# ScalarE writes the high halves of the normed rows and zeroes the stacking matrices, rows are made from an SBUF copy of the sums, high products come first, and activation tables are loaded ahead

## What was changed

- Norm: ScalarE writes hT_hi from PSUM (both halves m) and then hT from the same PSUM; VectorE's cast is dropped and only the subtraction is left.
- ScalarE copies the sum in bank AV to x_sb after the statistics (sum_kept), and VectorE makes the rows of norms 1 and 2 from that copy.
- The four zeroings of the stacker move from GpSimd (memset in the first MLP) to ScalarE (Copy with scale 0, one before the sum of norm 2 is kept and three after, when GpSimd has finished the low weights that read the ring slot).
- Logits of the first group of a layer: the high products of both row blocks come before the low ones. fc1 of the first EARLY blocks: all high products for both m, then the low ones; EARLY is 3 instead of 2.
- WARM_TURN, the filler matmuls after a norm's transposes in an MLP, is 3 instead of 5.
- A dummy Gelu stands ahead of the first MLP and the dummy Exp directly behind its gelus.

```diff
@@ -82,14 +82,14 @@
 TURNS = [("h", 0), ("kv", 0), ("kv", 1), ("kv", 2), ("p", 0), ("kv", 3), ("p", 1), ("kv", 4), ("p", 2), ("p", 3), ("kv", 5),
          ("h", 1), ("kv", 6), ("p", 4), ("p", 5), ("p", 7), ("h", 2)]
 FC1_PASSES = [(0, 0), (1, 0), (0, 1)]
-AHEAD, EARLY = 4, 2
+AHEAD, EARLY = 4, 3
 W_HIGH_AFTER = (2, 3, 4, 5)
 SECOND_BEFORE = {3: 1, 4: 2, 5: 3}
 SECOND_AFTER = {2: 0, 5: 4, 6: 5, 7: 6}
 VALUES = {4: (0, (0,)), 5: (0, (1, 2)), 6: (1, (0, 1)), 7: (1, (2,))}
 WARM_UP = 16
 WARM_FOLD = 2
-WARM_NORM, WARM_TURN = (5, 8), 5
+WARM_NORM, WARM_TURN = (5, 8), 3
 
 
 CONSTS = {}
@@ -426,8 +426,6 @@
                                   ).then_inc(sem("single_rows"), 1)
 
             pool.wait_ge(sem("single_rows"), 3)
-            for kind in range(4):
-                nc.gpsimd.memset(stacker[:, kind].bitcast(F32), 0.0).then_inc(sem("stacker_zero"), 1)
             pool.wait_ge(sem("stacker_zero"), 4)
             for j, halves in enumerate(PRODUCTS):
                 for side, half in enumerate(halves):
@@ -537,17 +535,25 @@
                 pe.wait_ge(sem("wkl_done"), g + 1)
                 pe.wait_ge(sem("bqkl_done"), g + 1)
                 wait(pe, "sub_done", g)
-                for qt in range(QT):
+                def high(qt):
                     rows = slice(qt * P, (qt + 1) * P)
                     for n, w in enumerate((WK_hi, WK_lo)):
                         for m in range(DC):
                             mm(ps[:, LOG + qt, 0:GC], hT_hi[:, m, rows], w[:, g % NG, m, :], n == 0 and m == 0, False)
                     for b in (bqk_hi, bqk_lo):
                         mm(ps[:, LOG + qt, 0:GC], ones_r[:], b[:, g % NG, :], False, False)
+
+                def low(qt):
                     pe.wait_ge(sem("hTl_done"), DC * (g // NG + 1))
                     for m in range(DC):
-                        ins = mm(ps[:, LOG + qt, 0:GC], hT_lo[:, m, rows], WK_hi[:, g % NG, m, :], False, m == DC - 1)
-                ins.then_inc(sem("logit_mm"), 1)
+                        ins = mm(ps[:, LOG + qt, 0:GC], hT_lo[:, m, qt * P:(qt + 1) * P], WK_hi[:, g % NG, m, :], False, m == DC - 1)
+                    return ins
+
+                if g % NG == 0:
+                    high(0); high(1); low(0)
+                else:
+                    high(0); low(0); high(1)
+                low(1).then_inc(sem("logit_mm"), 1)
 
             def Ft(g):
 
@@ -662,8 +668,8 @@
                             ins.then_inc(sem("fc2_mm"), 1)
 
 
-                for m in range(DC):
-                    for passes in (FC1_PASSES[:2], FC1_PASSES[2:]):
+                for passes in (FC1_PASSES[:2], FC1_PASSES[2:]):
+                    for m in range(DC):
                         for f in range(EARLY):
                             fc1(f, m, passes)
                 for f in range(EARLY, FC + AHEAD):
@@ -921,10 +927,20 @@
             def turned_norm(n):
                 act.wait_ge(sem("h_mm"), n + 1)
                 first = CONSTS["norm"][0] + n * 2 * DC
-                for m in range(DC):
-                    ins = A_(hT[:, m, :], ps[:, TURN, m * Q:(m + 1) * Q], ACT.Identity,
-                             scale=consts[:, first + m:first + m + 1], bias=consts[:, first + DC + m:first + DC + m + 1])
-                    ins.then_inc(sem("hT_done"), 1)
+                for dst, made in ((hT_hi, "hTh_done"), (hT, "hT_done")):
+                    for m in range(DC):
+                        A_(dst[:, m, :], ps[:, TURN, m * Q:(m + 1) * Q], ACT.Identity, scale=consts[:, first + m:first + m + 1],
+                           bias=consts[:, first + DC + m:first + DC + m + 1]).then_inc(sem(made), 1)
+
+            def stacker_zeros(kind):
+
+                A_(stacker[:, kind].rearrange("p i r -> p (i r)"), ones[:, 0:1].broadcast_to([P, PM * P]), ACT.Copy, scale=0.0
+                   ).then_inc(sem("stacker_zero"), 1)
+
+            def sum_kept(n):
+
+                act.wait_ge(sem("stats_done"), QT * (n + 1))
+                A_(x_sb[:].rearrange("p t d -> p (t d)"), ps[:, AV, :], ACT.Copy).then_inc(sem("sum_kept"), 1)
 
             def w_high(n, part):
                 act.wait_ge(sem(f"mlpw_in{n}{part // 2}"), 16)
@@ -943,11 +959,16 @@
             for g in range(2, NG):
                 kv_out(g); vw_hi(g - 1); bqk_high(g); pt_hi(g - 2); exp(g - 1); wk_hi(g)
             kv_out(4); vw_hi(3); pt_hi(2); exp(3); wk_hi(4)
-            bqk_high(4); weighted_bias(4, (0, 1)); pt_hi(3); weighted_bias(4, (2, 3)); kv_out(5); vw_hi(4); bqk_high(5); wk_hi(5)
+            bqk_high(4); weighted_bias(4, (0, 1)); pt_hi(3); weighted_bias(4, (2, 3)); kv_out(5); sum_kept(1); vw_hi(4); bqk_high(5); wk_hi(5)
             turned_norm(1); weighted_bias(5, (0, 1)); kv_out(6); weighted_bias(5, (2, 3)); exp(4); vw_hi(5); bqk_high(6)
             weighted_bias(6, (0, 1)); w_high(0, 0); wk_hi(6); exp(5); pt_hi(4); weighted_bias(6, (2, 3)); kv_out(7)
             weighted_bias(7, (0, 1)); w_high(0, 1); vw_hi(6); bqk_high(7); exp(6); wk_hi(7); pt_hi(5); weighted_bias(7, (2, 3))
             w_high(0, 2); pt_hi(6); exp(7); vw_hi(7); w_high(0, 3); pt_hi(7)
+            A_(warm_act[:], ones[:, 0:1], ACT.Gelu)
+            act.wait_ge(sem("w_lo_done0"), 2 * FC)
+            stacker_zeros(0)
+            sum_kept(2)
+            stacker_zeros(1); stacker_zeros(2); stacker_zeros(3)
 
             def mlp(n, func):
                 turned_norm(LAYERS + n)
@@ -970,6 +991,7 @@
             act.wait_ge(sem("av_mm"), G)
             act.wait_ge(sem("vareps_done"), LAYERS + 1)
             mlp(0, ACT.Gelu)
+            A_(warm_act[:], ones[:, 0:1], ACT.Exp)
 
 
             act.wait_ge(sem("lat_t_mm"), 1)
@@ -994,7 +1016,6 @@
                        scale=const("head", e, e + 1)[0:ROWS]).then_inc(sem("kst_a_done"), 1)
 
             q_stacked(0); k_stacked(0, 1)
-            A_(warm_act[:], ones[:, 0:1], ACT.Exp)
             q_stacked(1); k_stacked(1, 0); k_stacked(1, 1)
 
             def exps(i):
@@ -1108,9 +1129,11 @@
             def norm_rows(n):
                 dve.wait_ge(sem("rstd_done"), n + 1)
                 wait(dve, "h_mm", n)
+                if 0 < n < NORMS - 1:
+                    dve.wait_ge(sem("sum_kept"), n)
                 for qt in range(QT):
                     if n < NORMS - 1:
-                        ins = V.tensor_scalar(z_sb[:, qt, :], norm_source[n][:, qt, :], meanvar[:, qt, 0:1], rstd[:, qt, :],
+                        ins = V.tensor_scalar(z_sb[:, qt, :], x_sb[:, qt, :], meanvar[:, qt, 0:1], rstd[:, qt, :],
                                               ALU.subtract, ALU.mult)
                     else:
                         ins = V.tensor_scalar(z_sb[:, qt, :], ps[:, YB[qt], 0:D], rstd[:, qt, :], None, ALU.mult)
@@ -1119,8 +1142,6 @@
             def norm_halves(n):
                 for m in range(DC):
                     dve.wait_ge(sem("hT_done"), DC * n + m + 1)
-                    V.tensor_copy(hT_hi[:, m, :], hT[:, m, :]).then_inc(sem("hTh_done"), 1)
-                    dve.wait_ge(sem("hTh_done"), DC * n + m + 1)
                     V.tensor_tensor(hT_lo[:, m, :], hT[:, m, :], hT_hi[:, m, :].bitcast(F32), ALU.subtract
                                     ).then_inc(sem("hTl_done"), 1)
```

## The computation

```python
for i in (1, 2):                                  # pre-norm cross attention
    h = layer_norm(x, ln_i_scale, ln_i_offset)
    q = h @ wq_i + bq_i; k = ctx @ wk_i + bk_i; v = ctx @ wv_i + bv_i      # 16 heads x 128
    k, v = append(k, bias_k_i), append(v, bias_v_i)
    x = x + softmax(q k^T / sqrt(128)) v @ wo_i + bo_i
h = layer_norm(x, ln_mlp_scale, ln_mlp_offset)
x = x + gelu(h @ w_fc1 + b_fc1) @ w_fc2 + b_fc2    # 256 -> 1024 -> 256
lat = x
q = lat @ q_w + q_b; k, v = split(concat(ctx, lat) @ kv_w + kv_b)          # 16 heads x 16
y = softmax(mask(q k^T / 16)) v @ out_w + out_b + lat
y = rmsnorm(y, postnorm_w)
out = gelu_tanh(y @ mlp_w1 + mlp_b1) @ mlp_w2 + mlp_b2 + lat
```

## Baseline

| | us |
|---|---|
| timed runs (3): lowest / median / highest | 165.25 / 180.31 / 180.55 |
| the profiled execution's own time | 164.98 |
| its span, slowest of 8 cores (162.3 to 162.9) | 162.9 |
| PE busy | 152.0 (93%) |
| PEld busy (weight loads, beside PE) | 120.7 (74%) |
| DVE busy | 99.7 (61%) |
| POOL busy | 83.6 (51%) |
| ACT busy | 80.1 (49%) |
| chain that ended last: PE / POOL / issue / DVE / DMA | 54% / 14% / 14% / 8% / 5% |

### Its profile

One profiled execution on the slowest core, in us unless ns is written; L12 is line 12 of the kernel. 1 busy time (PEld: TensorE's weight loads), 2 busy tenths in 40 slices (PEclk: granted clock), 3 DMA queues, 4 the chain that ended last, 5 costly groups with the idle time before them and its releaser, 6 DMA issues.

```text
span 162.9 us, 3118 instructions; the slowest of 8 cores (162.3 to 162.9 us)
## 1 busy us (share of the span) xinstructions
PE 152.0 (93%) x1153; PEld 120.7 (74%) x1153; DVE 99.7 (61%) x207; ACT 80.1 (49%) x155; POOL 83.6 (51%) x125
## 2 busy tenths in 40 slices
PE   6989989899999999999989998979979999989992
PEld 2368578779698677978979587969967765647991
DVE  0441484566586477978694489476888774226831
ACT  3042422524437274796651399126968667265420
POOL 4230078888887437896998178055999000010000
PEclk9999999999999999999999999999999999999999
DMA  4899999999999789898000007000000000000001
GB/s 89 279 321 333 331 359 346 324 348 349 337 297 303 224 265 290 244 299 310 22 0 0 0 4 157 4 0 0 4 0 0 2 4 0 0 0 6 0 0 64
DMA packets 6914, 24.08 MB, mean 148 GB/s; under 512 B 755, under 2 KB 1779, under 8 KB 6260
## 3 DMA queue, kind: packets, MB, share of 16 engines
q1 hardware_dynamic: 6900, 23.90, 46.6%
HBM read 22.98 MB, written 0.26 MB: 143 GB/s over the span
## 4 chain that ended last, share of the span: by engine, by line
PE 54%; POOL 14%; issue 14%; DVE 8%; DMA 5%; ACT 2%; SPq 1%; POOLq 1%; DVEq 0%; ACTq 0%
PE ps L465 49%; POOL w_lo L361 7%; DMA ring<-in_wgroups 5%; POOL rowc L387 2%; PE ps L561 2%; PE ps L494 2%; DVE gT_hi L1175 1%; POOL bvw L381 1%; PE ps L599 1%; DVE mx L1074 1%; DVE p_sb L1078 1%; DVE pn L1091 1%; POOL bqk L369 1%; POOL Qst L445 1%; DVE gT_lo L1177 1%
## 5 line engine op out<-in xcount | busy, mean ns | idle before, releaser
L387 POOL TENSOR_TENSOR rowc<-rowc,bvw 128x256 f32<-128x256 f32 x32 | 25.4, 793 | 6.3 <-DVE hT_lo L1124 2.5
L361 POOL TENSOR_TENSOR w_lo<-ring,w_hi 128x256 fp32r<-128x256 f32 x32 | 22.7, 745 | 0.1
L465 PEld LDWEIGHTS ps<-kT,ring 128*128 128x128 f32 x128 | 14.9, 192 | 2.7 <-issue 2.7
L465 PE MATMUL ps<-kT,ring 128*128 128x65 f32 x128 | 15.5, 274 | 1.2 <-issue 0.8
L465 PE MATMUL ps<-ring,ctxT 128*64 128x256 f32 x128 | 15.8, 386 | 0.0
L354 POOL TENSOR_TENSOR rstd<-vareps,mhalf 128x2 f32<-128x2 f32 x4 | 2.8, 701 | 24.4 <-DVE vareps L1252 18.6
L1224 DVE TENSOR_REDUCE mx<-ps 128x2 f32<-128x640 f32 x16 | 13.0, 823 | 1.8 <-PE ps L465 1.3
L465 PE MATMUL ps<-warm 128*128 128x512 bf16 x41 | 12.8, 464 | 1.3 <-POOL warm L341 1.3
L465 PEld LDWEIGHTS ps<-ring,ctxT 128*64 128x64 f32 x128 | 8.4, 136 | 4.8 <-issue 1.1
L369 POOL TENSOR_TENSOR bqk<-kT,consts 128x260 f32<-128x260 f32 x8 | 5.0, 619 | 11.7 <-DVE kT L1044 9.3
L1005 ACT ACTIVATE plat<-ps 128x512 f32<-128x512 f32 x16 | 8.7, 595 | 4.4 <-PE ps L465 4.4
(11 more groups left out here) (173 smaller groups left out, 419.6 us busy)
## 6 DMA issues: line engine op xcount, KB each, us to landing
ring<-in_wgroups SPq DMA_DIRECT2D x32, 512.0 KB, 14.4
ring<-in_wmlp SPq DMA_DIRECT2D x4, 1024.0 KB, 10.6
l1w<-in_l1w SPq DMA_DIRECT2D x1, 1024.0 KB, 12.3
Kst<-single SPq DMA_DIRECT2D x1, 640.0 KB, 5.5
rows_bc<-in_rows SPq DMA_DIRECT2D x4, 128.0 KB, 12.5
x_sb<-in_x SPq DMA_DIRECT2D x1, 256.0 KB, 2.6
out<-out_sb SPq DMA_DIRECT2D x2, 128.0 KB, 2.2
consts<-in_consts SPq DMA_DIRECT2D x1, 99.0 KB, 5.6
```

Of the source, the lines that this page charges most:

```text
L361: nc.gpsimd.tensor_tensor(w_lo[n][:, W_LOW[c]], w_full[n][:, W_LOW[c]], w_hi[n][:, W_LOW[c]].bitcast(F32), ALU.subtract).then_inc(sem(f"w_ ...
L387: nc.gpsimd.tensor_tensor(rowc[:, g // NG], rowc[:, g // NG], bvw[:, g % 2, h], ALU.add).then_inc(sem("rowc_done"), 1)
L465: return pe.matmul(o, w, r, start=start, stop=stop, **k)
```

## Expected

TensorE, busy 93% of the span, was taken as the bound almost everywhere. Gains of 1.3 us (first MLP), 0.3 us (last MLP) and 0.1 us (Exp table) sum to 1.7 us off 165.25 us: 163.5 us, range 162.3 to 164.8.

## On the chip

Change in run time: -0.67%.

The changed kernel takes 0.9933 of the time of the one before, with a 95% interval of 0.991 to 0.9956: 20 timed runs of each, medians 164.5 and 165.52 us, lowest 163.74 and 164.94 us. The ratio compares the undisturbed runs alone; the medians are of all twenty. On 165.25 us it makes 1.1 us, or 164.1 us; 1.7 us were forecast.

What follows compares the result with a forecast made beforehand.

Steps and rivals of the forecast that it cites:

- the main cause: First MLP: with the stacker's zeros on ScalarE, VectorE's 1.94 us gT_hi cast and TensorE's 0.69 us stand go.
- the term for the first MLP: First MLP: the 66 of 96 matmuls left at 97.1 take 7.8 us, ending near 105.0 against 106.3: 1.3 us.
- The strongest case against the change: Second attention layer and first MLP's rows: ScalarE's added work holds up its evictions, costing over 2 us, ending at 166.6 us.
- the start of the first MLP's second layer: First MLP: hT_lo ends about where it did, so the second layer, at 97.33 before, hardly starts earlier than 97.0.
- The shorter rows: Norm ahead of the first MLP: rows read from SBUF cost about a 0.29 us cast, saving some 0.4 us.
- The last MLP: Last MLP: the missing cast and shorter warm-up give about 0.3 us.
- The shorter filler: After the norm's transposes: three warm-up matmuls instead of five leave room for a first product near 92.5 instead of 93.2.
- The earlier Exp table: Loading the Exp table earlier gives 0.1 us.

## Afterwards

### Why the prediction was right, and where a step of it missed

The prediction was 163.5 us, 1.7 us less than before, within 2%. The measured ratio was 0.9933 (0.991 to 0.9956), 1.1 us less, or 164.1 us. Faster, and by less than 2%, was right, and so was the main cause; the term for the first MLP was too large, 1.3 us where the stage came out 0.63 us shorter.

**The main cause of the gain held.** The gain comes from the zeroing of the four stacker matrices, taken off GpSimd: the prediction said that VectorE's cast would no longer be held by it, and TensorE no longer wait for that cast. Before, a VectorE cast of gT_hi that otherwise takes 0.29 us took 1.94 us, as long as GpSimd's four memsets (1.94 us) beside it, and TensorE stood 0.69 us for the halves made from it. After, the cast takes 0.37 us and that wait is gone. With the zeroing alone put back on GpSimd, the cast took 1.94 us again, the wait was back at 0.68 us, the stage from the norm's transposes to the first MLP's sums grew by 0.92 us (13.85 to 14.77, on all eight cores alike) and the kernel took 0.9978 (0.994 to 1.0015) of the time of before. So the zeroing is worth 0.92 of the 1.06 us by which core 7's last sums came earlier; the last MLP gave 0.31 us, and the first MLP's late second layer, below, took 0.3 us back. The Trainium skill, SBUF — State Buffer, section Who interferes with whom, says that VectorE's casts in a 2-port mode and GpSimd's instructions take one shared pair of SBUF ports in turn, and that ScalarE waits for nobody; the trace agrees that the cast is held beside GpSimd's memsets and ScalarE is not (the hold of 1.94 us spans four memsets and not one). A gelu on ScalarE beside the same memsets took 0.47 us, as elsewhere (0.48), and with the four zeroings on ScalarE at 0.62 us each VectorE's rows beside them took 0.74 us, as they did in the run with the zeroing back on GpSimd.

**Nor did ScalarE's new work cost anything in the second attention layer.** The strongest case against the change was that it would hold up ScalarE's evictions; but from the transposes of the second layer's norm to those ahead of the first MLP every core took 32.73 to 32.78 us, against 32.81 to 32.86 before. Ahead of the first MLP's norm ScalarE had stood idle for 6.12 us; the zeroings went there, and it was ready 0.61 us before the transposes were.

**The step that failed: the start of the first MLP's second layer.** The prediction held that hT_lo would end about where it did and that fc2 would start near 97.0 or 97.1 instead of 97.33 us. It started at 97.50 us. The 66 matmuls behind it took what was forecast (7.8 us, 97.50 to 105.34), so the late start is 0.4 us of what the MLP's term missed. Another 0.2 us is a reading: the prediction set its end against 106.3 us, where the chain of before has the MLP's sums at 106.07, so its own steps gave 1.1 us and not 1.3. Measured, the sums came 0.73 us earlier, 0.10 of it won ahead of the transposes. ScalarE writes both high halves before it writes hT, so hT_lo, which needs hT, ended 2.40 us after ScalarE's first write began instead of 2.08 us. Behind hT_lo stood GpSimd's memsets of vctx, the context's values for the second block, behind those VectorE's vctx additions, and behind those, in VectorE's order of instructions, the first gT_hi that fc2 needs. TensorE's wait there grew from 0.30 to 0.94 us: what fc1 had won by its earlier start was handed back as a wait before fc2. Two runs show it from both sides. With the cast of hT_hi put back on VectorE and nothing else changed, the first MLP's stage took 13.54 us instead of 13.85. With the vctx memsets released when the rows are made instead of by hT_lo, TensorE ran the MLP with no wait, the stage took 12.96 us, and the kernel 0.9865 (0.981 to 0.992) of the time of before; about a third of those 0.9 us came from VectorE's instructions being shorter once GpSimd's copies and casts ran before them.

**The shorter rows were worth less than forecast.** Rows made from SBUF instead of PSUM were to save 0.4 us on the way to the transposes. Two of them took 0.74 us instead of 0.99, and of these 0.25 us only 0.05 reached ScalarE: its first write of the norm began 2.55 us after VectorE's vareps, the norm's variance, instead of 2.60 (start to start). The transposes stood behind five filler matmuls in TensorE's queue; with three fillers the write began after 2.33 us. The first product started at 92.72 us, not near 92.5. The cast of the same size at 0.29 us was too good a model for a row: 0.74 us for two is 0.37 us each. In the second layer's norm, with GpSimd at work beside them, the rows from SBUF took 1.02 us, from PSUM 0.99, so the copy won nothing there.

**The last MLP held.** Forecast 0.3 us, measured 0.31 us (13.33 to 13.02): from the transposes to the first product 1.45 us instead of 1.84, then 11.48 us of matmuls instead of 11.40. Here no vctx chain hangs on hT_lo. With the cast back on VectorE this stage took 13.37 us, so there ScalarE's write of hT_hi brings the whole of it; over both MLPs it is worth nothing, 0.35 us won here and 0.31 us lost there, and that run took 0.9911 (0.988 to 0.9942), as good as the full change. The shorter filler gains nothing alone but was needed, by an estimate: here it starts at 145.90 us, and five of them, which took 1.24 us before, would have ended near 147.1, behind the first product's 146.77.

**The table loads.** The earlier Exp table was put at 0.1 us; the stage from the first MLP's sums to the last norm's transposes, which would show it, took 39.98 us instead of 40.00, so that term came to nothing. The Gelu table, whose load of 1.28 us ended at 94.91 us before, is now loaded ahead of the norm, yet the first gelu starts at 94.94 us, as it did at 94.93: it now waits 0.55 us for TensorE, which in the new order finishes its first block of fc1 only then. The order of the products was not measured by itself, neither here nor in the logits.

### What to carry to other kernels

Before an operand is made earlier on another engine, follow the other half of the pair too: what is written second on that engine may release a chain, on a third and fourth engine, that ends in the next stage's first operand. A wait that another engine holds for convenience, like the memsets that waited for the low half here, is worth moving first: that one semaphore gave 0.9 us, nearly as much as the whole change. And filler matmuls ahead of an awaited operand must be cut when the operand comes earlier, or the gain ends behind them: two fillers fewer gave 0.22 us here.

### What the runs showed of the hardware

- A VectorE cast that met a row of GpSimd memsets was held through all of them. With the zeroing on GpSimd the cast began 0.14 us after the first of four memsets of 0.53 to 0.55 us each and ended 0.14 us after the last, 1.94 us in all, in the kernel before and again with the zeroing put back. The Trainium skill, SBUF — State Buffer, section Who interferes with whom, says that whoever issues first has the shared ports for the whole instruction, which by itself would be a wait for one memset; here it was four.
- Beside GpSimd's small casts of the stacker the same VectorE cast took 0.37 to 0.39 us, beside its copies 0.53 us, and with that work done earlier (the vctx memsets released when the rows are made) 0.29 to 0.30 us every time.
